# A graph network on one core: seven picked tiles a step in place of five, with their one-hot rows and the hats formed on ScalarE

**Trace summary.** One profiled execution on the slowest core, in us unless ns is written; L12 is line 12 of the kernel. 1 busy time (PEld: TensorE's weight loads), 2 busy tenths in 40 slices (PEclk: granted clock), 3 DMA queues, 4 the chain that ended last, 5 costly groups with the idle time before them and its releaser, 6 DMA issues.

```text
span 14740.3 us, 208315 instructions
## 1 busy us (share of the span) xinstructions
PE 12207.4 (83%) x67351; PEld 9047.3 (61%) x67351; DVE 12156.1 (82%) x18286; ACT 2343.0 (16%) x3218; POOL 10946.4 (74%) x11127
## 2 busy tenths in 40 slices
PE   7888888888878888888878888888887888888886
PEld 3444444444466666766657766666775766667665
DVE  7888888888888888888878888788887888888887
ACT  1222222222211111111111111111111111111111
POOL 7777777777677777777767777777776777777775
PEclk9999999999988888898878888888887888988887
DMA  2111111111111111111111111111111111111111
GB/s 49 21 22 21 21 22 21 21 22 21 33 28 28 27 27 28 28 27 28 27 36 27 28 27 27 28 27 27 28 27 36 28 27 28 27 28 27 28 27 38
DMA packets 960171, 405.67 MB, mean 28 GB/s; under 512 B 690991, under 2 KB 912924, under 8 KB 959840
## 3 DMA queue, kind: packets, MB, share of 16 engines
q0 software_dynamic: 358176, 196.37, 9.0%
q1 hardware_dynamic: 431032, 178.93, 4.8%
q10 hardware_dynamic: 170888, 29.48, 1.1%
HBM read 367.17 MB, written 36.74 MB: 27 GB/s over the span
## 4 chain that ended last, share of the span: by engine, by line
POOL 29%; DVE 25%; PE 21%; issue 20%; DMA 3%; SPq 1%; DVEq 1%; POOLq 0%; ACT 0%; ACTq 0%
POOL xg L614 29%; PE ps L1733 8%; DVE row_hot L1336 5%; PE ps L1716 4%; DVE xg L1396 3%; DVE big L1392 3%; PE ps L1626 3%; DVE big L1400 2%; DMA xg<-x_rows,idx 1%; PE ps L1580 1%; PE ps L1643 1%; DVE R L1089 1%; DVE big L1056 1%; PE ps L1748 1%; DVE big L1179 1%
## 5 line engine op out<-in xcount | busy, mean ns | idle before, releaser
L614 POOL DMA_INDIRECT xg<-x_rows,idx x7914 | 7849.1, 992 | 2569.0 <-issue 2332.5
L1716 PE MATMUL ps<-big 128*128 128x128 f32 x18816 | 2923.8, 319 | 1405.2 <-DVE big L1400 1405.2
L1733 PE MATMUL ps<-x_high,row_hot 128*128 128x512 f32 x8766 | 3825.3, 436 | 5.8 <-issue 3.9
L614 POOL DMA_INDIRECT xg<-in_x,idx x3125 | 3007.3, 962 | 975.3 <-issue 939.9
L1733 PE MATMUL ps<-x_low,row_hot 128*128 128x512 f32 x8766 | 3637.7, 415 | 0.0
L1716 PEld LDWEIGHTS ps<-big 128*128 128x128 f32 x18816 | 2681.0, 227 | 1476.0 <-DVE big L1400 1475.9
L865 ACT COPY big<-ps 128x1024 f32<-128x1024 f32 x1176 | 1190.9, 1013 | 8557.4 <-PE ps L1716 8548.9
L1392 DVE TENSOR_TENSOR big<-ps,col_hot 128x512 f32<-128x512 f32 x1470 | 1009.4, 687 | 1483.7 <-PE ps L1736 768.6
L1733 PEld LDWEIGHTS ps<-x_high,row_hot 128*128 128x128 f32 x8766 | 1811.9, 207 | 640.0 <-issue 253.5
L1733 PEld LDWEIGHTS ps<-x_low,row_hot 128*128 128x128 f32 x8766 | 1799.6, 205 | 347.7
L1626 PEld LDWEIGHTS ps<-w,big 128*128 128x128 f32 x6272 | 1269.4, 205 | 713.1 <-issue 400.2
(11 more groups left out here) (163 smaller groups left out, 8766.8 us busy)
## 6 DMA issues: line engine op xcount, KB each, us to landing
xg<-x_rows,idx POOLq DMA_INDIRECT x7914, 2.4
row_of<-pick_rows SPq DMA_DIRECT2D x294, 320.0 KB, 3.5
xg<-in_x,idx POOLq DMA_INDIRECT x3125, 2.4
carry<-carry_items SPq DMA_DIRECT2D x392, 48.0 KB
agg_rows<-rts ACTq DMA_DIRECT2D x294, 64.0 KB
meta<-in_coord_t SPq DMA_DIRECT2D x294, 48.0 KB
big<-in_rad SPq DMA_DIRECT2D x196, 64.0 KB
idx<-in_src_t SPq DMA_DIRECT2D x392, 16.0 KB
```

The costliest lines, as they stand in the source:

```text
L614: return nc.gpsimd.indirect_dma_start(out=dst_tile, out_offset=None, in_=table, in_offset=bass.IndirectOffsetOnAxis(ap=index, axis=0))
L1716: tr = nc.tensor.matmul(ps[:, 2 * (ch % 2) + r // (tiles // 2), at:at + wide], layer.xm[:, ch % 4, r].rearrange("p a c -> p (a c)"), layer ...
L1733: nc.tensor.matmul(ps[:, bank, :], row_hot[:, k, b, :], x_part[:, b * ROW:b * ROW + ROW], start=(b == 0 and n == 0), stop=False)
```

**Starting point.**

- median of 3 runs: 14785.01 us (14745.85 to 14794.7)
- profiled execution, its time: 14742.18 us
- its span: 14740.3 us
- busy, whole span: PE 83%, DVE 82%, POOL 74%, ACT 16%
- mean granted TensorE clock: 0.891
- chain that ended last, by engine: POOL 29%, DVE 25%, PE 21%, issue 20%
- gathers of the layers (line 614): 7914, which is 3 x 98 steps x 27, less 24
- in 7900 to 10800 us: ScalarE: 395.5 us busy; copy of 128x1024 1013 ns, of 128x512 623 ns, of 128x128 266 ns
- the same: VectorE's chain for one pick: product 687 ns, reduction 686 ns, then `xm` 1224 ns
- the same: the operations of the hats on VectorE (lines 1351 to 1364): 250, 557, 556, 562, 424 and 290 ns
- one scan on VectorE, timeline: 9017.66 to 9022.79 us, seven operations; PE's totals start at 9022.85

**Task.**

```python
v = edge_attr * (KS - 1); lo = jnp.floor(v); f = v - lo          # KS = 4, three coordinates
basis = jnp.prod(jnp.where(bits[None] == 1, f[:, None, :], 1.0 - f[:, None, :]), axis=-1)
wi = idx[..., 0] + KS * idx[..., 1] + KS * KS * idx[..., 2]       # idx = clip(lo + bits, 0, KS - 1)
z = jnp.einsum('nc,kco->nko', x, W)
for s in range(basis.shape[1]):
    msg = msg + basis[:, s, None] * z[src, wi[:, s]]
agg = jax.ops.segment_sum(msg, dst, num_segments=n)
return agg / jnp.clip(cnt, 1.0)[:, None] + x @ R + b              # then batch norm, leaky, residual
```

**Patch.** PICKS becomes seven tiles of each step (7, 14, 15, 22, 23, 30, 31), so that 25 are gathered. TensorE does picks 0 and 1 before the sums of chunk 0, 2 and 3 before chunk 1, 4 and 5 before chunk 2, 6 before chunk 3. `row_hot` is now two halves of two picks each, formed by ScalarE as relu(1 - |window - row|) in pairs of picks: seven Abs activations of 128x256 and one Relu of 128x1792 for a pair. The hats too are formed by ScalarE (Relu and Abs with a bias, then relu(1 - ...) over 128x384), a step ahead; VectorE copies the first coordinate's hats into PSUM. The rest of the diff, not shown, merges semaphores.

```diff
-PICKS = (7, 15, 23, 30, 31)
+PICKS = (7, 14, 15, 22, 23, 30, 31)
+AHEAD = ((0, 1), (2, 3), (4, 5), (6,))
+PAIRS = tuple(range(k, min(k + 2, len(PICKS))) for k in range(0, len(PICKS), 2))
...
-        row_hot = sb("row_hot", [P, PK, WB, P], F32R)
+        assert len(AHEAD) == 4 and sum(AHEAD, ()) == tuple(range(PK))
+        row_hot = sb("row_hot", [P, 2, 2, WB, P], F32R)
...
+        def half_of(k, par):
+
+            j = k // 2
+            return (len(PAIRS) * par + j) % 2, k % 2
...
-            def l1_step(l, i, par, with_rows, twice=0):
+            def form_rows(l, i, par, twice, j):
+
+                ks, half = PAIRS[j], (len(PAIRS) * par + j) % 2
+                n1, count = l * STEPS + i, len(PAIRS)
+                if j == 0:
+                    act.wait_ge(row_loaded[par], loads(path, par, l, twice))
+                before = n1 if j > 1 else n1 - 1
+                if due(before + 1):
+                    act.wait_ge(pick_done, PK * before + PAIRS[(j - 2) % count].stop)
+                hot = row_hot[:, half, 0:len(ks)]
+                for b in range(WB):
+                    far = nc.scalar.activation(hot[:, :, b, :], row_of[:, par, ks.start:ks.stop, :], ACT.Abs,
+                                               bias=window_ids[:, b:b + 1], scale=-1.0)
+                far.then_inc(act_step, 1)
+                act.wait_ge(act_step, STEPS + (2 + count) * n1 + 3 + j)
+                hot = hot.rearrange("p k b e -> p (k b e)")
+                nc.scalar.activation(hot, hot.bitcast(F32), ACT.Relu, bias=1.0, scale=-1.0
+                                     ).then_inc(row_hot_ready, len(ks))
+
+            def form_slopes(l, i, par, twice):
+
+                n1 = l * STEPS + i
+                act.wait_ge(meta_loaded[par], 2 * loads(path, par, l + 1, twice))
+                act.wait_ge(meta_used, n1 + STEPS)
+                nc.scalar.activation(slopes[:, :, :, 0], meta[:, par, 0:3, :], ACT.Relu, scale=3.0
+                                     ).then_inc(act_step, 1)
+                each = 2 + (len(PAIRS) if path.picks else 0)
+                act.wait_ge(act_step, STEPS + each * n1 + 1)
+                for k in range(1, 4):
+                    slope = nc.scalar.activation(slopes[:, :, :, k], slopes[:, :, :, 0], ACT.Relu if k == 3 else ACT.Abs,
+                                                 bias=slot_ids[:, k:k + 1], scale=-1.0)
+                slope.then_inc(act_step, 1)
+                act.wait_ge(act_step, STEPS + each * n1 + 2)
+                nc.scalar.activation(off[:], off[:], ACT.Relu, bias=1.0, scale=-1.0).then_inc(hats_ready, 1)
...
+            def l1_step(l, i, par, with_rows, twice=0, more=True):
...
+                own, coming = twice + 2, twice + 2 + 2 * par
...
+                    quarter, rest = divmod(4 * ch + 4, layer.chunks)
+                    if rest:
+                        continue
+                    if path.picks and quarter < 3:
+                        for j in range(2, len(PAIRS)):
+                            if j == quarter + 1:
+                                form_rows(l, i, par, own, j)
+                    if more and quarter == 3:
+                        form_slopes(l, i + 1, 1 - par, coming)
+                        if path.picks:
+                            form_rows(l, i + 1, 1 - par, coming, 0)
+                    if more and path.picks and quarter == 4:
+                        form_rows(l, i + 1, 1 - par, coming, 1)
...
+                form_slopes(l, 0, 0, 2)
+                if path.picks:
+                    for j in range(2):
+                        form_rows(l, 0, 0, 2, j)
...
             def l1_step(l, i, par, twice, prior, with_scan):
                 n = (l + 1) * STEPS + i
                 n1 = l * STEPS + i
-                if path.picks:
-                    dve.wait_ge(row_loaded[par], loads(path, par, l, twice))
-                    if due(n1):
-                        dve.wait_ge(pick_out, 2 * PK * n1)
-                for k in range(len(path.picks)):
-                    v.tensor_tensor(row_hot[:, k], row_of[:, par, k, :].unsqueeze(1).to_broadcast([P, WB, P]),
-                                    rows_ps.unsqueeze(2).to_broadcast([P, WB, P]), ALU.is_equal
-                                    ).then_inc(row_hot_ready, 1)
+                if path.picks and due(n1):
+                    dve.wait_ge(pick_out, 2 * PK * n1)
                 dve.wait_ge(meta_loaded[par], 2 * loads(path, par, l + 1, twice))
 
                 if due(n1):
@@ -1348,28 +1398,13 @@
                     prior = prior + 1
                     dve.wait_ge(dve_step, prior)
 
-                v.tensor_scalar(coord.rearrange("p (d n) -> p d n", d=3), meta[:, par, 0:3, :], 3.0, 3.0, ALU.mult, ALU.min
-                                ).then_inc(dve_step, 1)
-                dve.wait_ge(dve_step, prior + 1)
-                for to in (off[:], near):
-                    v.scalar_tensor_tensor(to.rearrange("p (m k) -> p m k", k=4),
-                                           coord.unsqueeze(2).to_broadcast([P, 3 * STEP, 4]), 0.0,
-                                           slot_ids[:, 0:4].unsqueeze(1).to_broadcast([P, 3 * STEP, 4]),
-                                           ALU.max, ALU.subtract).then_inc(dve_step, 1)
-                dve.wait_ge(dve_step, prior + 3)
-                v.scalar_tensor_tensor(near, off[:], -1.0, near, ALU.mult, ALU.min).then_inc(dve_step, 1)
-                dve.wait_ge(dve_step, prior + 4)
-                v.tensor_scalar(off[:, 0:8 * STEP], near[:, 4 * STEP:12 * STEP], 1.0, 0.0, ALU.add, ALU.max
-                                ).then_inc(dve_step, 1)
-                v.tensor_scalar(near[:, 0:4 * STEP], near[:, 0:4 * STEP], 1.0, 0.0, ALU.add, ALU.max
-                                ).then_inc(dve_step, 1)
-                dve.wait_ge(dve_step, prior + 5)
                 v.tensor_tensor(spot, ids_ps[:, 0:count].unsqueeze(1).to_broadcast([P, STEP, count]),
-                                slots.unsqueeze(2).to_broadcast([P, STEP, count]), ALU.is_equal).then_inc(meta_used, 1)
+                                slots.unsqueeze(2).to_broadcast([P, STEP, count]), ALU.is_equal)
+                dve.wait_ge(hats_ready, n1 + 1)
+                v.tensor_copy(hat_low.rearrange("p n k -> p (n k)"), off[:, 0:4 * STEP])
                 v.tensor_tensor(hat_outer, hats[:, 1].unsqueeze(3).to_broadcast([P, STEP, 4, 4]),
-                                hats[:, 0].unsqueeze(2).to_broadcast([P, STEP, 4, 4]), ALU.mult).then_inc(dve_step, 1)
+                                hats[:, 0].unsqueeze(2).to_broadcast([P, STEP, 4, 4]), ALU.mult).then_inc(meta_used, 1)
                 dve.wait_ge(meta_used, n + 1)
...
                 if path.picks:
                     v.tensor_tensor(col_hot[:], ids_ps.unsqueeze(1).to_broadcast([P, PK, J]),
                                     pick_col[:, ds(i, 1), :].rearrange("p o k -> p (o k)").unsqueeze(2)
@@ -1401,7 +1436,7 @@
                                     xg[:, par, its, :].unsqueeze(2).to_broadcast([P, tiles, GROUP, CH]),
                                     ALU.mult).then_inc(xm_ready[ch], 1)
                     if ch == SCAN_AT and with_scan:
-                        scan(n - 2, prior + 7, P, l + 1, par, twice - 2)
+                        scan(n - 2, prior, P, l + 1, par, twice - 2)
 
             def in_two(whole, cols):
 
@@ -1412,7 +1447,6 @@
                 if path.picks:
...
+
+        def half_of(k, par):
...
                 for ch in range(chunks):
                     if path.picks:
-                        for k in range(2) if ch == 0 else range(ch + 1, min(ch + 2, PK)):
+                        for k in AHEAD[ch]:
                             pick_products(l, i, par, k)
```

More of the change, by code:

```diff
@@ L274, in graph_kernel @@
         ps = ctx.enter_context(nc.psum_tensor("ps", [P, 8, BANK], F32))
-        near = ps[:, 4, 0:12 * STEP]
         hat_low = ps[:, 4, 0:4 * STEP].rearrange("p (n k) -> p n k", k=4)
-        hats = off[:, 0:8 * STEP].rearrange("p (d n k) -> p d n k", d=2, k=4)
-        coord = ps[:, 4, 12 * STEP:15 * STEP]
+        slopes = off[:].rearrange("p (d n k) -> p d n k", d=3, k=4)
+        hats = slopes[:, 1:3]
         ids_ps = ps[:, 4, 15 * STEP:15 * STEP + J]
-        rows_ps = ps[:, 4, 15 * STEP + J:15 * STEP + J + WB]
         loaded, x0_loaded = sem("loaded"), sem("x0_loaded")
         ends_in, reach_ready, reach_out = sem("ends_in"), sem("reach_ready"), sem("reach_out")
-        last_in, runs_counted = sem("last_in"), sem("runs_counted")
+        tiles_in, runs_counted = sem("tiles_in"), sem("runs_counted")
         dve_step = sem("dve_step")
@@ L290, in graph_kernel @@
         tables_in, tables_ready = sem("tables_in"), sem("tables_ready")
-        tile_end_in, runs_ready, runs_stored = sem("tile_end_in"), sem("runs_ready"), sem("runs_stored")
+        runs_ready, runs_stored = sem("runs_ready"), sem("runs_stored")
         runs_in, run_idx_ready = sem("runs_in"), sem("run_idx_ready")
```

(75 more changed lines are left out.)

**Outcome.** New time over old: 1.0975, so slower.

The changed kernel takes 16213.5 us (16205.54 to 16219.53, 10 runs) where the kernel before takes 14773.68 us (10 runs): ratio 1.0975, 95% interval 1.0955 to 1.0994, 1440 us more.

The account below looks back on a forecast made before the run. TensorE was to bound the step: 32.0 us of work plus waits of 2.76 and 2.6 us make 37.4, plus 1.5 for the clock 38.9; 3.5 us more over 294 steps, about 1030 us, gives 15800 us (15350 to 16250).

Parts of the forecast that it names:

- GpSimd bounds before, and its relief is worth nothing: In the layers, 27 gathers take 34.8 us of a 35.4 us step; two fewer (2.6 us) leave GpSimd 32.2 us.
- TensorE's sum of 32.0 us of work a step at full clock: TensorE's layer step before any wait: seven picks 20.7 us, four item sums 8.1, taps 2.1, totals about 1.1.
- The two bare waits: TensorE's uncovered waits each step: 2.76 us on xm before chunk 3's sums, some 2.6 us of the totals for the scan.
- The allowance for the clock: 1.5 us a layer step added for TensorE's clock falling to half after idle stretches, making 38.9 us from 37.4.
- ScalarE's new work fits and is ahead of its use: ScalarE's forming in each layer step, estimated at some 17 us, fits beside its present 4.8 us and is done ahead.
- The strongest way to the other side: Layer steps: full clock, TensorE's waits nearly vanish, VectorE runs ahead; near 34 us a step, about 14380 us; faster 0.06.

**Why the prediction was right, and where its sum was thin.**

**The main cause.** The two added picks (tiles whose rows TensorE takes from the node table by products with the one-hot rows) put 5.9 us of products on TensorE in each of the 294 layer steps. TensorE had stood idle for 5.8 us a step, and it still does: its idle time is waiting for VectorE's chain. The step went from 35.4 us, set by GpSimd's gathers, to 40.3 us, set by TensorE with those waits. With the five picks of before and all the forming on ScalarE kept, the kernel took 14677 us, ratio 0.9928; so the whole loss comes with the two picks. With 10 of the 14 products of each of two picks left out and everything else of the change in place, it took 15407 us, 807 us less. Doing the twelve large products of each of two picks twice in the old kernel, 5.5 us a step, with ScalarE, VectorE and the gathers as they were, cost 539 us.

**The waits have the same sum, but another make-up.** Before (7900 to 10800 us, 81.8 steps), TensorE's waits were

```profile
PE ps L1716 <- DVE big L1400: 384.3, 172, 3.4
PE ps L1580 <- DVE last L1092: 91.4, 75, 2.1
```

which is 4.7 us a step for `xm` (VectorE's operand of the item sums, made from a pick's rows) and 1.1 us of TensorE's totals for VectorE's scan. After, they are 2.8 and 3.0 us. So TensorE did take 1.9 us a step of new work into its idle time: that part went together with VectorE's waits for gathered rows, 156 us in 2900 us before and none listed after. And a new wait of the same size came: the totals wait longer for the scan, most likely because a pick that chunk 1 needs is now issued just ahead of that chunk's sums.

The account of one step, from 2900 to 3600 us in the middle of each of three traces: the kernel before, the changed kernel, and the changed kernel with the totals moved from behind the sums of chunk 1 to between picks 4 and 5. The wait is what the waits table gives for TensorE, divided by the steps. The loss to the clock is half the time at the lower level, which makes it the step times the shortfall of the mean clock. The work is the rest.

| us a step | before | changed | totals between picks 4 and 5 |
|---|---|---|---|
| step | 35.4 | 40.3 | 37.3 |
| TensorE waits | 5.8 | 5.8 | 3.9 |
| mean clock | 0.89 | 0.92 | 0.96 |
| lost to the lower clock | 3.9 | 3.2 | 1.5 |
| work at full clock | 25.7 | 31.3 | 31.9 |

The last two kernels do the same work, so the account is good to some 0.6 us. The work differs from before by 5.6 to 6.2 us, where two picks of 2.95 us make 5.9.

**GpSimd bounds before, and its relief is worth nothing.** Right. Two gathers fewer are 2.6 us, and they turned into idle time: GpSimd waits 811 us for TensorE's sums in 3600 us after the change, against 58 us in 2900 before.

**TensorE's sum of 32.0 us of work a step at full clock.** Right, if a little high: 31.3 by the account.

**The two bare waits, one on `xm` ahead of the sums of chunk 3 and one of the totals for the scan.** Right, nearly to the tenth. The wait on `xm` was put at 2.76 us and measured 2.76. The wait of the totals for the scan was put at 2.6 and measured 2.99. Their values of now, 2.76 and 1.95, were read from one step; over the stretch the kernel before has 4.7 and 1.1. Moving the totals between picks 4 and 5 took the wait for the scan away and 849 us with it, ratio to the kernel before 1.0425 in place of 1.0975; so the placing of the totals is over half of the loss, but even without it the two picks do not pay.

**The allowance for the clock.** This is the term that was too small: 1.5 us a step, against about 3.2 measured. With 0.4 us more for the scan's wait and 0.7 us less of work, that makes the 1.4 us a step by which 16213 exceeds 15800. That the errors have opposite signs was luck: by this account, with the work at its forecast 32.0 us, the time would have come to about 16400 us, above the range. In a step of the changed kernel each of the two waits was followed by a stretch of about 3.4 us at the lower of TensorE's two levels, at a granted clock of 0.5, and about half of each is lost; over 3600 us all 89 waits for the scan and 64 of the 90 on `xm` have one behind them. The trace of before already had the price to read: a mean of 0.89 over 35.4 us is 3.9 us lost, and two of its waits were going to stay. When the totals' wait went, the mean clock rose from 0.92 to 0.96. When pick 6 was moved so that the wait on `xm` went and one for ScalarE's rows came, the low stretches stood behind the waits that were left, and none at the sums that had waited for `xm`. The Trainium skill, "TensorE: Matmul & The Clock Gate", section "Why this matters for your kernels", tells authors to leave TensorE no idle gap beyond a certain length between bursts of matmuls, since it then drops to half rate. These traces agree that a drop follows a gap, but the gap that the page names is somewhat longer than the waits here, and 2.76 us were often enough.

**ScalarE's new work fits and is ahead of its use.** Right, but with little room. It was estimated at 17 us a step and is 18.5 us. It costs nothing in the changed kernel, where the first rows of a step are ready 3.7 us before TensorE asks for them. When pick 6 was issued a chunk earlier to cover the wait on `xm`, that margin was used up: TensorE then stood 3.9 us a step for ScalarE's rows, and the kernel took 16737 us, ratio 1.132. The Trainium skill, "ScalarE: Activation LUTs", section "Rules for kernel authors", budgets 0.3 us for an activation and 0.83 ns an element; as an estimate that would be 0.51 and 1.79 us for 256 and 1792 elements, and the trace has 0.498 and 1.702 us.

**The strongest way to the other side, that a relieved VectorE runs ahead and TensorE's waits vanish.** It did not come: VectorE's busy share fell from 82% to 67%, but 14.3 us a step of its idle time is waiting for the picks' products. VectorE was relieved, but it takes turns with TensorE and could not run ahead of it.

**What stays open.** The doubled products in the old kernel cost 1.8 us a step, the two new picks 4.9. Moving the totals, which takes out most of the scan's wait and its low stretch, gives back 2.9 of that difference of 3.1; whether pick 2, now needed in the chunk before which it is issued, costs anything beyond delaying the scan, and whether it is what lengthened the scan's wait, was not tried by itself. Nor was a kernel without the wait on `xm` that keeps ScalarE's rows on time.

**What to carry to other kernels.**

Before moving work from the engine that bounds to the one next to it, take that engine's work at full clock from the pitch in the timeline, and add only those waits that sit in a chain with another engine; idle time of that sort takes in no new work unless the new work can be put into it. Take the waits from a long stretch of the trace and not from one step, and price each such wait on TensorE with the low stretch that may follow it. And where one instruction waits in order for a scan on another engine, place it behind work that is already free to run: here that alone was 5% of the time.

**What the runs showed of the hardware.**

That cutting TensorE's work can lower its mean clock was not expected. With 20 products fewer a step (ten of the products of two picks each left out) and the same two waits, the clock fell from 0.92 to 0.86, and only 2.7 of 4.6 us came back. Its low stretches are longer: the one behind the wait for the scan took 6.8 us in every step from 8400 to 11400 us (from about 10012 to 10018.7 us in one of them), where the changed kernel has 3.4 us in 81 of 89; the one behind the wait on `xm` took 3.4 us, now in every step. With 24 products more in the old kernel the mean clock rose from 0.89 to 0.94, as the waits fell from 5.8 to 4.0 us a step.
